# A mixture-of-experts transformer block: scale factors of a head one head sooner, a second place for the weights, four gathers under way

**Trace summary.** How to read it: one execution, slowest core, us unless ns; L and a number is a source line. 1 busy time by engine, 2 the same in 40 slices (tenths; PEclk the granted TensorE clock), 3 DMA queues, 4 the chain that set the end, 5 groups by cost and what they waited for, 6 DMA issues and landing times.

```text
span 2185.8 us, 34259 instructions
## 1 busy us (share of the span) xinstructions
PE 1957.9 (90%) x9819; PEld 1149.1 (53%) x9821; DVE 1473.3 (67%) x3673; ACT 1115.4 (51%) x1638; POOL 561.5 (26%) x585
## 2 busy tenths in 40 slices
PE   5899999999999999999999998789999999999445
PEld 2444444444444444444444443578877777787334
DVE  6788788788788788788788787465458433334333
ACT  3566666666666666666666665333341444442000
POOL 5413113113113113113113214340011322222332
PEclk8999999999999999999999999999999999999777
DMA  5487887887887887987887987964310999994333
GB/s 200 97 157 159 176 156 159 177 155 159 177 155 159 177 155 159 178 154 159 177 155 159 178 155 158 207 200 130 92 64 1 283 289 309 296 303 149 114 110 111
DMA packets 932245, 366.65 MB, mean 168 GB/s; under 512 B 754800, under 2 KB 885920, under 8 KB 932128
## 3 DMA queue, kind: packets, MB, share of 16 engines
q1 hardware_dynamic: 921888, 331.93, 67.7%
q0 software_dynamic: 10240, 33.56, 5.0%
HBM read 138.86 MB, written 41.94 MB: 83 GB/s over the span
## 4 chain that ended last, share of the span: by engine, by line
PE 48%; DVE 19%; issue 13%; DMA 9%; POOL 4%; ACT 4%; SPq 2%; DVEq 1%; POOLq 0%; ACTq 0%
DVE p_lo L1273 8%; PE gen L1682 6%; PE gen L1683 6%; PE gen L1684 6%; DMA gath<-yb_dram,slot_u 5%; PE strip L1682 4%; PE strip L1982 4%; PE strip L1684 4%; PE strip L1683 4%; PE pv L1682 3%; PE pv L1684 3%; PE pv L1683 3%; DVE exps L1249 3%; DMA wd_sb<-in_L_ffn_Wd 2%; ACT p_hi L934 2%
## 5 line engine op out<-in xcount | busy, mean ns | idle before, releaser
L925 ACT ACTIVATE exps<-exps,nbias,logit_now 128x128 f32<-128x128 f32 (+15 forms) x256 | 329.8, 1289 | 202.4 <-DVE cmin L1259 200.4
L1273 DVE SCALAR_TENSOR_TENSOR p_lo<-exps,rinv,p_hi 128x512 f16<-128x512 f32 (+3 forms) x256 | 411.2, 1632 | 23.8 <-ACT p_hi L934 23.3
L934 ACT ACTIVATE p_hi<-exps,rinv 128x512 f16<-128x512 f32 (+3 forms) x256 | 333.3, 1349 | 37.0 <-DVE rinv L1268 20.0
L1249 DVE TENSOR_SCALAR_CACHE_REDUCE exps<-strip 128x512 f32<-128x512 f32 x384 | 249.7, 685 | 136.6 <-PE strip L1684 134.6
L1682 PE MATMUL strip<-kT_hi,qT_hi 128*128 128x512 f16 (+3 forms) x640 | 225.9, 356 | 84.1 <-DVE kT_lo L1197 44.1
L1682 PE MATMUL pv<-pT,v 128*128 128x512 f16 (+3 forms) x640 | 222.6, 348 | 8.7 <-DMA pT<-p_lo 8.7
L1683 PE MATMUL strip<-kT_lo,qT_hi 128*128 128x512 f16 (+3 forms) x640 | 227.1, 355 | 0.0
L1684 PE MATMUL strip<-kT_hi,qT_lo 128*128 128x512 f16 (+3 forms) x640 | 224.5, 354 | 0.0
L1683 PE MATMUL pv<-pT,v 128*128 128x512 f16 (+3 forms) x640 | 222.6, 348 | 0.0
L1684 PE MATMUL pv<-pT,v 128*128 128x512 f16 (+3 forms) x640 | 219.3, 348 | 0.0
L1682 PEld LDWEIGHTS strip<-kT_hi,qT_hi 128*128 128x128 f16 x640 | 63.2, 99 | 191.2 <-DVE exps L1249 87.8
(11 more groups left out here) (271 smaller groups left out, 4465.6 us busy)
## 6 DMA issues: line engine op xcount, KB each, us to landing
at_dram<-at_f SPq DMA_DIRECT2D x64, 256.0 KB, 2.8
wg_sb<-in_L_ffn_Wg SPq DMA_DIRECT2D x64, 256.0 KB
wu_sb<-in_L_ffn_Wu SPq DMA_DIRECT2D x64, 256.0 KB
wd_sb<-in_L_ffn_Wd SPq DMA_DIRECT2D x64, 256.0 KB
yb_dram<-yb SPq DMA_DIRECT2D x64, 256.0 KB
a_f<-at_dram SPq DMA_DIRECT2D x58, 256.0 KB, 2.8
pT<-p_hi SPq DMA_TRANSPOSE x320, 3.3
pT<-p_lo SPq DMA_TRANSPOSE x320, 3.3
```

What stands on the lines that cost most here:

```text
L925: nc.scalar.activation(row, row, ACT.Exp, bias=nbias[:, t:t + 1], scale=logit_now[:, 0:1], accum_out=rsum[:, t:t + 1]).then_inc(row_probs, 1)
L934: nc.scalar.activation(p_hi16[:, 0:j + 1, t, :], row, ACT.Copy, scale=rinv[:, t:t + 1]).then_inc(p_hi, 1)
L1249: nc.vector.tensor_scalar(exps[:, t, 512 * ch:512 * ch + w], strip[u % STRIPS][:, 0:w], 1.0, None, ALU.mult, ALU.max, accum_out=cmax[:, t, ...
L1273: nc.vector.scalar_tensor_tensor(p_lo16[:, 0:j + 1, t, :], row, rinv[:, t:t + 1], p_hi16[:, 0:j + 1, t, :], ALU.mult, ALU.subtract).then_i ...
```

**Old kernel.**

| what | value |
|---|---|
| time, median of 3 runs | 2193.92 us (2187.71 to 2194.69) |
| the profiled execution | 2187.56 us, span 2185.8 us, mean granted clock 0.969 |
| busy: TensorE, VectorE, ScalarE, GpSimd | 90%, 67%, 51%, 26% of the span |
| one head, 705.57 to 786.80 us | 81.23 us; TensorE busy 76.26, VectorE 66.58, ScalarE 53.63 |
| columns of the factors in that head, on VectorE | 715.95 to 717.81 us |
| TensorE's waits in that head (705 to 787) | 2.5 us for VectorE's scores, 2.4 us for its low half of k |
| the tail, 1990 to 2186 us | 196.0 us; TensorE busy 113.73, VectorE 78.28, GpSimd 67.51; granted clock 0.81; DMA engines 0.36 |

**Task.**

```python
def attn(x, Q_w, Q_b, K_w, K_b, V_w, V_b, O_w, O_b):     # x: 1 x 2048 x 512, 16 heads of 128
    q = einsum('bpm,hmd->bphd', x, Q_w) + Q_b            # k and v in the same way
    logits = einsum('bqhd,bkhd->bhqk', q, k) / sqrt(128)
    scores = softmax(where(causal_mask, NEG, logits))
    return einsum('bqhd,hdm->bqm', einsum('bhqk,bkhd->bqhd', scores, v), O_w) + O_b

def ffn(x, Wr, router_bias, Wg, Wu, Wd, Sg, Su, Sd):     # E=64 experts, K=4, CAP=128, 2 shared experts
    scores = softmax(flat @ Wr + router_bias)            # flat: 2048 x 512
    topk_scores, topk_idx = top_k(scores, 4)             # normalised to w; pos = place in the expert
    xb[eid, pos] = flat[tok]
    yb = (silu(xb @ Wg) * (xb @ Wu)) @ Wd                # by expert
    out[tok] += yb[eid, pos] * (w * (pos < CAP))
    return out + sum_s (silu(flat @ Sg[s]) * (flat @ Su[s])) @ Sd[s]

sa, ca, ga, sb, cb, gb = silu(c) @ wmod                  # ga, gb kept at least 0.25 from zero
x = x + ga * attn(layernorm(x) * (1 + ca) + sa, ...)
x = x + gb * ffn(layernorm(x) * (1 + cb) + sb, ...)
```

**Change tried.** The weights scaled by feature get a 32-bit place of their own beside the raw ones, so a raw weight can be loaded again as soon as it is scaled. GpSimd's preparation of a head is cut in two, and runs one head further ahead of the split. The bound of the next head's weights is multiplied on TensorE in the first block's stage, between the projections and the fourth block's sum of the head before, and VectorE works out factors and their columns there, into a second set of columns that is copied at the old place. ScalarE's absolute values move to the fourth block's stage. In the prologue one weight is scaled before the first low halves, not three, and one gate of the modulation moves into the first stage. In the tail a pair of gathers waits for the pair two before it, not one.

```diff
-        logit_next = keep.place("logit_next", [P, 2], F32)
-        logit_now = keep.place("logit_now", [P, 2], F32)
-        bias_s = keep.place("bias_s", [P, 2], F32)
+        LOGIT_UP, LOGIT_DOWN, BIAS_Q, BIAS_K, SIZE_V, BIAS_V, COLS = range(7)
+        cols_next = keep.place("cols_next", [P, COLS], F32)
+        cols_now = keep.place("cols_now", [P, COLS], F32)
...
-        a.at = w_at + 6 * DC * P * 4
+        w_f = [a.place(f"w{n}_f", [P, DC, P], F32) for n in "qkv"]
+        assert a.at == w_at + 6 * DC * P * 4
...
             def load_weights(h):
                 for n in range(3):
-                    sp.wait_ge(w_split, h * 3 + (n + 1))
+                    sp.wait_ge(w_featured, h * 3 + (n + 1))
                     sp.dma_start(raw[n][:], w_dram[n][bass.ds(h + 1, 1)].rearrange("o p c d -> (o p) c d")
...
+            load_weights(0)
             stage(0, 0, None, (0, 1))
-            with sp.Fori(0, H - 1) as h:
-                load_weights(h)
+            with sp.Fori(0, H - 2) as h:
+                load_weights(h + 1)
                 for hh, j, prev, nxt in stages(h, False):
                     stage(hh, j, prev, nxt)
+            for hh, j, prev, nxt in stages(H - 2, False):
+                stage(hh, j, prev, nxt)
 
...
 
             def by_feature(n):
-                return nc.gpsimd.tensor_tensor(raw[n][:], raw[n][:], h_bound[:].unsqueeze(2).to_broadcast([P, DC, P]),
+                return nc.gpsimd.tensor_tensor(w_f[n][:], raw[n][:], h_bound[:].unsqueeze(2).to_broadcast([P, DC, P]),
                                                ALU.mult)
...
-                nc.gpsimd.tensor_tensor(raw[n][:], raw[n][:], fac[:, n:n + 1, :].to_broadcast([P, DC, P]), ALU.mult
+                nc.gpsimd.tensor_tensor(w_f[n][:], w_f[n][:], fac[:, n:n + 1, :].to_broadcast([P, DC, P]), ALU.mult
                                         ).then_inc(w_step, 1)
                 wait_alone(w_step, h * 6 + (2 * n + 1))
...
                 for n in range(3):
                     wait_alone(raw_landed[n], h * 16 + 16)
                     by_feature(n).then_inc(w_featured, 1)
-                wait_alone(at_scaled, h * 2 + 2)
-                wait_alone(cols_ready, h)
+                wait_alone(fac_step, h * FAC_STEPS)
                 take_bias(h)
                 wait_alone(bias_ready, h + 1)
                 wait_alone(w_summed, h)
...
+
+            def split_weights(h):
                 wait_alone(gen_done, nth("v", QB - 1, h - 1))
                 for n in range(3):
                     split(n, h)
...
             pool.wait_ge(h_bounded, 1)
-            pool.wait_ge(abs_ready, 1)
-            for n in range(3):
+
+            def first_weights(n):
+                pool.wait_ge(raw_landed[n], 16)
                 by_feature(n).then_inc(w_featured, 1)
-            pool.wait_ge(w_featured, 3)
+                pool.wait_ge(w_featured, n + 1)
+
+            first_weights(0)
+            ln_lo(0)
             split(0, 0)
-            ln_lo(0)
+            first_weights(1)
             split(1, 0)
+            first_weights(2)
             ln_scales(0, 2)
             ln_scales(0, 3)
...
-            with pool.Fori(0, H - 1) as h:
-                prepare(h + 1)
+            prepare(1)
+            with pool.Fori(0, H - 2) as h:
+                split_weights(h + 1)
+                prepare(h + 2)
...
                 pool.wait_ge(gath_free, t + 1)
                 for k in range(TOPK):
-                    n = 2 * t + k // 2 - 1
+                    n = 2 * t + k // 2 - 2
                     if k % 2 == 0 and n >= 0:
                         pool.wait_ge(g_landed[n // 2 % GATHS][n % 2], 32 * (n // (2 * GATHS) + 1))
...
-                    if j == 1 and weights:
-                        weight_sizes(h + 1)
+                    if j == QB - 1 and ahead is not None:
+                        weight_sizes(ahead)
                     gen_hi_of("v", nxt[1], nxt[0])
...
+                wait_alone(fac_step, h * FAC_STEPS + 4)
                 nc.vector.tensor_reduce(fac_col[:], fac_tmp[:], AX_X, ALU.add).then_inc(fac_step, 1)
-                nc.vector.tensor_copy(logit_now[:], logit_next[:])
-                wait_alone(fac_step, h * 5 + 5)
                 wait_alone(bias_ready, h + 1)
+                nc.vector.tensor_copy(cols_next[:, BIAS_V:BIAS_V + 1], bias_now[:, 2:3])
+                wait_alone(fac_step, h * FAC_STEPS + 5)
+                nc.vector.scalar_tensor_tensor(cols_next[:, BIAS_Q:BIAS_Q + 2], bias_now[:, 0:2], H_TOP, fac_col[:, 0:2],
+                                               ALU.mult, ALU.mult)
+                nc.vector.reciprocal(cols_next[:, SIZE_V:SIZE_V + 1], fac_col[:, 2:3]).then_inc(fac_step, 1)
+
+            def take_columns(h):
+
+                wait_alone(fac_step, h * FAC_STEPS + FAC_STEPS)
                 wait_alone(at_scaled, h * 2 + 2)
-                nc.vector.scalar_tensor_tensor(bias_s[:], bias_now[:, 0:2], H_TOP, fac_col[:, 0:2], ALU.mult, ALU.mult)
-                nc.vector.reciprocal(v_most[:], fac_col[:, 2:3]).then_inc(cols_ready, 1)
+                nc.vector.tensor_copy(cols_now[:], cols_next[:]).then_inc(cols_ready, 1)
 
...
-                        factor_columns(h + 1)
+                        take_columns(h + 1)
                 probs_lo(h, j, 2)
                 probs_lo(h, j, 3)
                 if nxt is not None:
...
                         gen_out_of("k", jn, hn)
-                    if j == 2 and weights:
+                    if isinstance(h, int) and h == 0 and j == 0:
+                        dve.wait_ge(mod_mm, 7)
+                        gate(pv[:], gb_bc)
+                        dve.sem_inc(mod_out, 1)
+                    if j == 0 and ahead:
                         factors(h + 1, bounds)
+                        factor_columns(h + 1)
                     if jn in (0, 2):
                         gen_out_of("v", jn, hn)
 
...
             dve.sem_inc(at_scaled, 2)
-            normalise_x(1)
             factors(0, gen[2][:, 0:3 * P].rearrange("p (n d) -> p n d", n=3))
             factor_columns(0)
+            take_columns(0)
+            normalise_x(1)
             ln_stat_of(2)
             ln_stat_of(3)
...
 
-            dve.wait_ge(mod_mm, 7)
-            gate(pv[:], gb_bc)
...
-            def score(h, j, weights=True):
+            def score(h, j, bounds=True):
                 pe.wait_ge(gen_out, nth("k", j, h) + GENS)
                 for n, (t, ch, w) in enumerate(score_units(j)):
                     u = strips_before(j) + n
-                    if j == QB - 1 and n == STRIPS - 1 and weights:
+                    if j == 1 and n == STRIPS - 1 and bounds:
                         pe.wait_ge(bound_out, h + 2)
...
-            def stage(h, j, prev, nxt, weights=True):
-                score(h, j, weights)
+            def next_bounds(h):
+                pe.wait_ge(strip_out, h * NSTRIP + (STRIPS + strips_before(1)))
+                weight_bounds(h + 1, strip[STRIPS - 1])
+
+            def stage(h, j, prev, nxt, bounds=True, ahead=True):
+                score(h, j, bounds)
                 if j == 0:
                     project("q", *reversed(nxt))
                     project("k", *reversed(nxt))
+                    if ahead and prev is not None:
+                        next_bounds(h)
                 if prev is not None:
                     sum_values(*prev)
-                if j == 2 and weights:
-                    pe.wait_ge(strip_out, h * NSTRIP + (STRIPS + strips_before(3)))
-                    weight_bounds(h + 1, strip[STRIPS - 1])
                 if nxt is not None:
                     hn, jn = nxt
                     if j > 0:
                         project("q", jn, hn)
                         project("k", jn, hn)
                     project("v", jn, hn)
+                if prev is None:
+                    next_bounds(h)
 
```

More of the change, by code:

```diff
@@ L112, in adaln_block @@
         shift_most = keep.place("shift_most", [P, DC], F32)
-        v_most = keep.place("v_most", [P, 1], F32)
         at_scale = keep.place("at_scale", [P, 1], F32)
@@ L401, in adaln_block @@
         NSTRIP = strips_before(QB)
+        FAC_STEPS = 6
         assert NG % GENS == 0 and NSTRIP % STRIPS == 0
@@ L756, in split @@
                 wait_alone(fac_ready, h + 1)
-                nc.gpsimd.tensor_tensor(raw[n][:], raw[n][:], fac[:, n:n + 1, :].to_broadcast([P, DC, P]), ALU.mult
+                nc.gpsimd.tensor_tensor(w_f[n][:], w_f[n][:], fac[:, n:n + 1, :].to_broadcast([P, DC, P]), ALU.mult
                                         ).then_inc(w_step, 1)
                 wait_alone(w_step, h * 6 + (2 * n + 1))
-                nc.gpsimd.tensor_copy(w_hi_t[n][:], raw[n][:]).then_inc(w_step, 1)
+                nc.gpsimd.tensor_copy(w_hi_t[n][:], w_f[n][:]).then_inc(w_step, 1)
                 wait_alone(w_step, h * 6 + (2 * n + 2))
-                nc.gpsimd.tensor_tensor(w_lo_t[n][:], raw[n][:], w_hi_t[n][:], ALU.subtract).then_inc(w_split, 1)
```

(72 more changed lines are left out.)

**Estimate beforehand.** The prediction took the tail as bound by gathers' landings and the heads' gain by TensorE's idle time. Tail 70, heads 38 and prologue 5 sum to about 113 us, giving 2080 us, range 2040 to 2130.

**Effect.** New time over old: 0.9501, so faster.

The kernel takes 2081.47 us (median of 4 runs, 2080.39 to 2085.3) against 2191.78 us before; the ratio is 0.9501, with a 95% interval of 0.9479 to 0.9523. The forecast was 2080 us. The profiled execution has a span of 2080.6 us against 2185.8.

A forecast was written before the change was run, and what follows sets the result against it.

The forecast's parts named there:

- Tail: From the first gather to the end: with four gathers under way, 110 to 130 us instead of 194, about 70 us gained.
- Rival, a queue that serves one pair at a time: Tail's gathers: landings take twice as long, tail stays 194 us, factors delay TensorE 1 to 2 us a head; slower, chance 0.03.
- Heads: Factors and columns move from VectorE's fourth-block queue to its idle time beside that block's sum: 35 to 40 us over 15 heads.
- The bound of 2.6 us a head: Per head: about 2.6 of TensorE's 5 idle us hang on VectorE's queue, which limits what the move brings back.
- So they fit: Beside the fourth block's sum: factors (3.7 us) and columns (1.9 us) fit VectorE's 8.52 us of idle time.
- The cost of ScalarE's absolute values: Per head: three absolute-value passes on ScalarE precede the next head's value split and may cost a microsecond of the gain.
- Prologue: Before the heads: perhaps 5 us gained from the earlier low halves.

**Why the prediction was right, and which steps missed.**

The main cause of the gain is the wait in the tail. Before, each pair of gathers waited for the landing of the pair before it, 4.9 to 6.7 us a pair; with one more pair under way GpSimd issues a gather every 1.6 us on average and the tail falls from 193.7 to 120.8 us. With that wait alone moved one pair back the kernel before fell from 2193.27 to 2116.97 us, 76.3 of the whole change's 110.3 us (2191.78 to 2081.47).

- **Tail, 110 to 130 us forecast for 194, a gain of about 70.** Right: 120.8 us, 72.9 less. That the pace would pass to GpSimd's issue and TensorE held too: TensorE is busy 102 us of the tail. The 64 gathers took 101 us to issue, not 90, as some landings still hold GpSimd, for 10.0 us in all. With three pairs under way these waits fell to 0.9 us, but the kernel took 2096.33 us, 15 more; 6.3 of these lie in the tail, which has a stand of 10 us of unknown cause, so what the last waits cost is not settled.
- **Rival, a queue that serves one pair at a time.** It fell: VectorE's wait for landings went from 94.4 to 13.8 us. Its other half, that the factors overfill VectorE's idle stretch and hold TensorE 1 to 2 us a head, came true in part: TensorE waits 12.8 us in twelve heads for the first causal operation, 1.1 us each, and still a head is 2.4 us shorter.
- **Heads, 35 to 40 us for moving factors and columns into VectorE's idle stretch beside the fourth block's sum.** Right in size: 33.3 us over 14 heads, 81.82 to 79.43 us each; and 37.1 us are lost when only their place is put back. But the number was right by luck, as two errors cancel. The bound of 2.6 us a head was read from TensorE's waits (2.5 us for scores, 2.4 for the low half of k in one head), and the move is worth more: with VectorE's loop written out, so that it jumps nowhere, a head takes 77.53 us, 4.5 less than the 82.05 with the factors in their old place, where the jump stays but no stand is seen. About 1.9 us of that is given back, because the factors fill the idle stretch (8.52 us before, 3.22 after) in which the jump had been hidden. After the jump VectorE stands 1.6 to 2.2 us before the first causal operation, in 13 heads of 14, all but the one entered without a jump. "So they fit" was true of the operations and missed the jump, which needs room as well.
- **The cost of ScalarE's absolute values, perhaps a microsecond a head.** It did not come. In the head shown VectorE idles 0.25 us before the first block's value split, where it idled 0.40.
- **Prologue, 5 us.** Missed in its sum. The first head's first result comes 4.7 us earlier, but the head that follows takes 5.6 us more: TensorE stands 4.3 us there for GpSimd's sum of sizes, which the bounds need, and 3.7 us for the modulation's gate, which moved into this stretch. With bounds and factors in their old place TensorE stands 8.3 us for the gate alone and the stretch takes as long (82.9 us), so the gate's new place is enough to give back what the low halves won. The term is about zero (0.9 us lost).
- **The second place for the weights.** The prediction put no price on it, and it has none by itself: the kernel with it, but with the factors in their old place, takes 2118.59 us, within 2 us of the kernel before with only the gathers' wait changed. GpSimd's scaling moved from beside the second block (VectorE's low halves there went from 1.63 to 1.27 us) to beside the fourth (from 2.34 to 2.60 us, or to 2.70 with the factors in their old place), and the two cancel.

So the gain, 113 us forecast, is 110.3 by the medians; of the 105.2 us between the two profiled executions 73 are the tail's, 33 the heads', and none the prologue's. The two main parts add up to about the whole: the gathers' wait alone gains 76.3 us, and the factors' place 37.1.

**What to carry to other kernels.**

Where a chain of waits goes issue, landing, issue, count how many transfers are under way; one more pair turned VectorE's wait of 94 us into 14, and a third pair brought no gain here. When work is moved into an engine's idle stretch, look for what that stretch had been hiding, a loop's jump above all, and keep some of it free or write the loop out. And price a second engine's work by what it overlaps: moving it can lengthen one group by what it shortens another.

**What the runs showed of the hardware that was not expected.**

- **A loop's jump on VectorE.** From the last operation before the jump (724.21) to the first that stands behind it (729.89) 5.7 us pass, with the first score operation between them on time. In that stretch two transfers start on a DMA queue that the profile names `instruction`. With 8.5 us of idle time, as before, two such transfers lie inside it and no stand is seen. With the loop written out there is none at this place, the queue moves 47 packets in the whole span instead of 90, and the kernel is 31.5 us shorter, 26.6 of them in the heads. The Trainium skill, in "Runtime: NRT & Kernel Launch", section "Instruction fetch mechanics", says that a taken branch to a target that is not held at the time makes the engine wait for its instructions to be fetched. The runs agree with it, with the transfers at the jump, a stand of 1.6 to 2.2 us behind each of 13 jumps in the kernel after, and none without one.
- **Six gathers under way brought no gain.** The landings held GpSimd for 0.9 us only, yet the kernel was 15 us slower than with four. Of these 6.3 lie in the tail, where VectorE and ScalarE stood for 10 us behind a matmul whose record ends 16 us sooner, and 8.6 ahead of the first gather, where the instructions are the same. That more transfers are the cause is not shown.
